# Output projection behind the first token part evicted by ScalarE, its residual added by an accumulating transfer

**Trace summary.** One profiled execution on the slowest core, in us unless ns is written; L12 is line 12 of the kernel. 1 busy time (PEld: TensorE's weight loads), 2 busy tenths in 40 slices (PEclk: granted clock), 3 DMA queues, 4 the chain that ended last, 5 costly groups with the idle time before them and its releaser, 6 DMA issues.

```text
span 1708.6 us, 27311 instructions; the slowest of 8 cores (1695.3 to 1708.6 us)
## 1 busy us (share of the span) xinstructions
PE 1637.6 (96%) x8500; PEld 821.3 (48%) x8500; DVE 926.1 (54%) x1242; ACT 989.3 (58%) x1246; POOL 158.8 (9%) x262
## 2 busy tenths in 40 slices
PE   2999999999999999998996999999999999999999
PEld 1554444445445445443452455555555555555554
DVE  3842122688888887888658533333443444444442
ACT  2643445788888888786445677777754333333331
POOL 0000000111111111114533000000000000000000
PEclk8999999999999999999999999999999999999999
DMA  8927999644644644548977688888845565666562
GB/s 198 282 99 177 280 284 309 153 140 130 157 134 131 160 130 137 147 137 146 257 256 247 233 304 289 291 299 287 295 174 197 191 217 197 220 219 216 197 221 68
DMA packets 62484, 350.65 MB, mean 205 GB/s; under 512 B 7552, under 2 KB 12288, under 8 KB 27648
## 3 DMA queue, kind: packets, MB, share of 16 engines
q1 hardware_dynamic: 39168, 284.71, 48.3%
q0 software_dynamic: 13376, 45.62, 15.0%
q10 hardware_dynamic: 9792, 18.49, 3.0%
HBM read 368.18 MB, written 14.68 MB: 224 GB/s over the span
## 4 chain that ended last, share of the span: by engine, by line
PE 86%; DMA 6%; issue 3%; DVE 3%; ACT 1%; SPq 0%; POOL 0%; DVEq 0%; ACTq 0%; POOLq 0%
PE ps L1441 23%; PE ps L1431 21%; PE ps L1259 18%; PE ps L1235 12%; PE ps L1278 4%; PE ps L1294 4%; DMA AR<-xtr 2%; DMA AR<-w 1%; PE ps L1303 1%; DMA AR<-xg 1%; DMA x2d<-AR 1%; DMA AR<-wvr 1%; PE ps L1223 1%; DVE AR L792 1%; DVE AR L709 1%
## 5 line engine op out<-in xcount | busy, mean ns | idle before, releaser
L792 DVE SCALAR_TENSOR_TENSOR AR<-AR,small 128x2048 bf16<-128x2048 f32 (+1 forms) x132 | 303.6, 2303 | 399.1 <-ACT AR L1118 399.1
L1118 ACT ACTIVATE AR<-AR,small 128x2048 bf16<-128x2048 f32 (+1 forms) x132 | 256.7, 1948 | 288.1 <-PE ps L1441 243.9
L1431 PE MATMUL ps<-AR 128*128 128x384 bf16 (+1 forms) x2048 | 393.1, 355 | 10.0 <-DVE AR L892 5.7
L1259 PE MATMUL ps<-AR 128*128 128x512 bf16 (+1 forms) x1536 | 393.6, 370 | 0.9 <-DVE AR L649 0.9
L1441 PE MATMUL ps<-AR 128*128 128x512 bf16 (+1 forms) x2048 | 387.6, 352 | 1.1 <-ACT AR L1177 1.1
L998 ACT ACTIVATE AR<-AR 128x2048 f32<-128x2048 f32 x128 | 243.9, 1906 | 135.2 <-DMA AR<-w 123.3
L1431 PEld LDWEIGHTS ps<-AR 128*128 128x128 bf16 x2048 | 200.7, 98 | 201.6 <-issue 18.4
L1441 PEld LDWEIGHTS ps<-AR 128*128 128x128 bf16 x2048 | 200.4, 98 | 188.3 <-issue 1.5
L1050 ACT ACTIVATE AR<-ps,small 128x512 bf16<-128x512 f32 (+2 forms) x416 | 250.5, 631 | 67.5 <-PE ps L1278 25.2
L709 DVE TENSOR_TENSOR AR<-AR 128x512 f32<-128x512 bf16 (+3 forms) x384 | 228.1, 594 | 57.0 <-ACT AR L1050 35.8
L1235 PE MATMUL ps<-AR 128*128 128x512 bf16 x1024 | 227.4, 383 | 9.8 <-DMA AR<-wvr 9.8
(11 more groups left out here) (84 smaller groups left out, 807.4 us busy)
## 6 DMA issues: line engine op xcount, KB each, us to landing
AR<-w SPq DMA_DIRECT2D x256, 1024.0 KB, 6.7
AR<-wkq POOLq DMA_DIRECT2D x32, 512.0 KB, 10.8
AR<-xg SPq DMA_DIRECT2D x15, 1024.0 KB, 17.8
AR<-wvr POOLq DMA_DIRECT2D x16, 512.0 KB, 14.6
AR<-wor POOLq DMA_DIRECT2D x16, 512.0 KB, 17.1
AR<-x2d ACTq DMA_DIRECT2D x16, 448.0 KB, 6.0
AR<-xtr POOLq DMA_DIRECT2D x16, 256.0 KB, 3.8
x2d<-AR POOLq DMA_DIRECT2D x16, 256.0 KB, 8.8
```

The costliest lines, as they stand in the source:

```text
L792: inst = v.scalar_tensor_tensor(out=buf, in0=stg(n)[:, o:o + buf.shape[1]], scalar=TC[1 if k < 64 else 2], in1=buf, op0=ALU.is_ge, op1=ALU ...
L1118: inst = s.activation(out=buf, in_=stg(n)[:, o:o + buf.shape[1]], func=AF.Sign, scale=SGN_S, bias=TB[1 if k < 64 else 2])
L1259: inst = t.matmul(bank(qc % 2)[:, 0:w], wt[:, dc * 128:(dc + 1) * 128], L.xt(dc)[:, c0:c0 + w], start=(dc == 0), stop=(dc == 15))
L1431: inst = t.matmul(bank(fbank(f))[:, 0:w], wcol(fc, dc), L.x2n(dc, p), start=(dc == 0), stop=(dc == 15))
```

**Starting point.**

- median of 3 runs: 1708.51 us
- profiled execution: its time; its span (core 7, the slowest): 1710.14 us; 1708.6 us
- spans of cores 0 to 3: 1695.3, 1698.6, 1695.9, 1700.5 us
- spans of cores 4 to 7: 1707.3, 1707.2, 1704.9, 1708.6 us
- core 7 busy: TensorE, VectorE, ScalarE, GpSimd: 1637.6, 926.1, 989.3, 158.8 us
- core 3: output projection's matmuls, first to last start: 530.9 to 682.2 us
- core 3: evictions L837, first to last start: 562.8 to 692.2 us
- core 3: additions L852, last start: 694.0 us
- core 7: output projection's matmuls, first to last start: 777.6 to 908.3 us
- core 7, 888 to 928 us: TensorE busy, VectorE busy: 24.80 of 40, 36.98 of 40 us
- core 3, 575 to 630 us: share of the DMA engines, rate: 0.99, 323 GB/s
- core 3, 630 to 682 us, mean of one: eviction L837, square L1160, addition on GpSimd L620, store issue L611: 605, 518, 1319, 557 ns

**Reference program.**

```python
x = x + attn(layernorm(x)) @ w_out + b_out        # this sum is called x2
q1, q2 = absmean_quant(w1), absmean_quant(w2)     # sign(w) * (|w| >= 0.7 * mean|w|)
x = x + (gelu(layernorm(x) @ q1.T + b1) @ q2.T + b2)
```

**Modification.** From the 17th tile on, ScalarE evicts the PSUM tile with the bias alone into x2's place; GpSimd then issues a transfer that adds the residual from DRAM to it (`accum_op`), and the square, the sum, the store and the sum of squares of tile n run two rounds later, once that transfer has landed. The first 16 tiles stay as they were. The residual's loads ahead of time are gone.

```diff
@@ -285,7 +285,7 @@
            "bfd", "bfa", "ngb", "sc", "ex", "mk", "av", "ac", "hl", "dnm", "dln", "rcd", "ao", "sm"]
         + [f"wo{i}" for i in range(16)] + ["rh0", "rh1", "rh2", "rh3", "rs0", "rs1", "rs2"] + [f"re{i}" for i in range(16)]
         + [f"x2s{i}" for i in range(4)]
-        + ["opm", "opev", "sqc", "a1", "a2", "stm", "lnv", "lna", "nsb", "nrm",
+        + ["opm", "opev", "opea", "xac0", "xac1", "xac2", "xac3", "sqc", "a1", "a2", "stm", "lnv", "lna", "nsb", "nrm",
            "thrv", "thrt", "hs", "sgn", "qf", "f1m", "gel", "f2m", "yev", "xr0", "xr1", "ys0", "ys1"])
 
 
@@ -494,7 +494,8 @@
             obank = lambda n: bank(n if n < 2 else OB[(n - 2) % 7])
             fbank = lambda f: OB[(NC - 2 + f) % 7]
             proj = lambda h, k: (L.kT(h) if C.GRP[k][0] == "k" else L.qT(h))[:, C.GRP[k][1]:C.GRP[k][1] + C.GRP[k][2]]
-            last_ex = {}
+            evd = lambda c: (sem["opev"], c + 1) if c < 16 else (sem["opea"], c - 15)
+            xacc = lambda n: (sem[f"xac{n % 4}"], 16 * ((n - 16) // 4 + 1))
 
             def wcol(k, c):
                 for buf, o in L.wq(k):
@@ -603,22 +604,41 @@
                 if not C.EARLY:
                     for j in range(nr, 16):
                         resid0(j)
-                for n in range(NC):
+
+                def store(n):
                     j, p = n % 16, n // 16
-                    gp.wait_ge(sem["opev"], n + 1)
                     if n >= 4:
                         gp.wait_ge(sem[f"x2s{n % 4}"], 16 * (n // 4))
                     gp.dma_start(out=x2d[j, :, P0[p]:P0[p] + W[p]], in_=L.x2s(j, p)).then_inc(sem[f"x2s{n % 4}"], 16)
-                    if j >= 1:
-                        gp.wait_ge(sem["sqc"], n + 1)
-                        if j == 1 and p >= 2:
-                            gp.wait_ge(sem["stm"], 2 * p - 2)
-                        if j >= 2:
-                            gp.wait_ge(sem["a2"], a2_done(n) - 1)
-                        w = W[p]
-                        acc = L.acc2(p)[:, 0:w]
-                        gp.tensor_tensor(out=acc, in0=L.sq2(0)[:, 0:w] if j == 1 else acc,
-                                         in1=L.sq2(n)[:, 0:w], op=ALU.add).then_inc(sem["a2"], 1)
+
+                def sq_add(n):
+                    j, p = n % 16, n // 16
+                    if j == 0:
+                        return
+                    gp.wait_ge(sem["sqc"], n + 1)
+                    if j == 1 and p >= 2:
+                        gp.wait_ge(sem["stm"], 2 * p - 2)
+                    if j >= 2:
+                        gp.wait_ge(sem["a2"], a2_done(n) - 1)
+                    w = W[p]
+                    acc = L.acc2(p)[:, 0:w]
+                    gp.tensor_tensor(out=acc, in0=L.sq2(0)[:, 0:w] if j == 1 else acc,
+                                     in1=L.sq2(n)[:, 0:w], op=ALU.add).then_inc(sem["a2"], 1)
+                for n in range(NC + 2):
+                    j, p = n % 16, n // 16
+                    if n < NC:
+                        gp.wait_ge(*evd(n))
+                    if n < 16:
+                        store(n)
+                        sq_add(n)
+                        continue
+                    if n < NC:
+                        gp.dma_start(out=L.x2s(j, p), in_=xtr[j, :, P0[p]:P0[p] + W[p]], accum_op=ALU.add
+                                     ).then_inc(sem[f"xac{n % 4}"], 16)
+                    if n >= 18:
+                        gp.wait_ge(*xacc(n - 2))
+                        store(n - 2)
+                        sq_add(n - 2)
 
             def vector_program(v):
                 def stats(i):
@@ -826,15 +846,8 @@
                     w = W[p]
                     v.wait_ge(sem["opm"], n + 1)
                     x2 = L.x2s(j, p)[:, 0:w]
-                    res = x2
-                    if p >= 1 and C.EARLY:
-                        v.wait_ge(sem[f"re{j}"], 16 * p)
-                    elif p >= 1:
-                        v.wait_ge(sem[f"rs{n % 3}"], 16 * ((n - 16) // 3 + 1))
-                        res = L.rsb(n)[:, 0:w]
-                    else:
-                        v.wait_ge(sem[f"rh{j // 4}"], 64)
-                    v.scalar_tensor_tensor(out=x2, in0=obank(n)[:, 0:w], scalar=ccol(BO + j), in1=res,
+                    v.wait_ge(sem[f"rh{j // 4}"], 64)
+                    v.scalar_tensor_tensor(out=x2, in0=obank(n)[:, 0:w], scalar=ccol(BO + j), in1=x2,
                                            op0=ALU.add, op1=ALU.add).then_inc(sem["opev"], 1)
 
                 def x2_add(n):
@@ -843,7 +856,7 @@
                     if j == 0:
                         return
                     w = W[p]
-                    v.wait_ge(sem["opev"], n + 1)
+                    v.wait_ge(*(xacc(n) if p else evd(n)))
                     if j == 1 and p >= 2:
                         v.wait_ge(sem["stm"], 2 * p - 3)
                     if j >= 2:
@@ -886,7 +899,7 @@
                     v.wait_ge(sem["nsb"], 8 * p + e + 1)
                     if e == 0:
                         v.wait_ge(sem["lna"], 2 * p + 2)
-                        v.wait_ge(sem["opev"], 16 * p + 16)
+                        v.wait_ge(*evd(16 * p + 15))
                         if p == NPT - 1:
                             v.wait_ge(sem["a2"], 15 * NPT)
                     v.tensor_tensor(out=L.x2npair(e, p), in0=L.x2pair(e, p),
@@ -900,12 +913,15 @@
 
                 nw = 0
                 for n in range(NC):
-                    op_evict(n)
                     p, i = n // 16 - 1, n % 16
-                    if i >= 1:
-                        x2_add(n - 1)
-                    if i == 15:
-                        x2_add(n)
+                    if n < 16:
+                        op_evict(n)
+                        if i >= 1:
+                            x2_add(n - 1)
+                        if i == 15:
+                            x2_add(n)
+                    elif n >= 18:
+                        x2_add(n - 2)
                     if p >= 0 and i == C.S1 + 1:
                         ln2_mean(p)
                     if p >= 0 and i == C.S2:
@@ -922,6 +938,8 @@
                     for _ in range(C.QV.get(n, 0)):
                         quant(nw)
                         nw += 1
+                x2_add(NC - 2)
+                x2_add(NC - 1)
                 for _ in range(C.QL):
                     quant(nw)
                     nw += 1
@@ -1126,38 +1144,36 @@
                     s.wait_ge(sem["lna"], 2 * p + 1)
                     s.activation(out=rs, in_=rs, func=AF.Exp, scale=-0.5).then_inc(sem["lna"], 1)
 
-                def resid(n):
+                def op_evict_act(n):
                     j, p = n % 16, n // 16
-                    if C.EARLY:
-                        if p == 1 and j == 0:
-                            s.wait_ge(sem["av"], NG)
-                            s.wait_ge(sem["ac"], C.ADDH * H)
-                            s.wait_ge(sem["ao"], ND)
-                        if p >= 2:
-                            s.wait_ge(sem["nrm"], j // 2 + 1)
-                        s.dma_start(out=L.x2s(j, p), in_=xtr[j, :, P0[p]:P0[p] + W[p]]).then_inc(sem[f"re{j}"], 16)
+                    s.wait_ge(sem["opm"], n + 1)
+                    if n == 16:
+                        s.wait_ge(sem["av"], NG)
+                        s.wait_ge(sem["ac"], C.ADDH * H)
+                        s.wait_ge(sem["ao"], ND)
+                    if p == 2:
+                        s.wait_ge(sem["nrm"], j // 2 + 1)
+                    s.activation(out=L.x2s(j, p)[:, 0:W[p]], in_=obank(n)[:, 0:W[p]], func=AF.Identity,
+                                 bias=ccol(BO + j)).then_inc(sem["opea"], 1)
+
+                def square2(n):
+                    if n >= 16:
+                        s.wait_ge(*xacc(n))
                     else:
-                        if n >= 19:
-                            s.wait_ge(sem["opev"], n - 2)
-                        s.dma_start(out=L.rsb(n)[:, 0:W[p]], in_=xtr[j, :, P0[p]:P0[p] + W[p]]
-                                    ).then_inc(sem[f"rs{n % 3}"], 16)
-
-                nw = 0
-                nres = 16
-                for n in range(NC):
-                    s.wait_ge(sem["opev"], n + 1)
-                    if C.EARLY:
-                        while nres < 48 and (n >= nres - 16 + 1 if nres < 32 else n >= 22 + (nres - 32) * 3 // 4):
-                            resid(nres)
-                            nres += 1
-                    else:
-                        while nres < 32 and (n >= 7 + 2 * (nres - 16) if nres < 19 else n >= nres - 3):
-                            resid(nres)
-                            nres += 1
+                        s.wait_ge(*evd(n))
                     if n >= 2:
                         s.wait_ge(sem["a2"], a2_done(n - 2))
                     w = W[n // 16]
                     s.square(out=L.sq2(n)[:, 0:w], in_=L.x2s(n % 16, n // 16)[:, 0:w]).then_inc(sem["sqc"], 1)
+
+                nw = 0
+                for n in range(NC):
```

(14 more changed lines are left out.)

**Predicted.** Cores 0 to 3 were to be bound by the residual transfer's round trip: 613 plus 31 x 3.8 gives 731 us against 694, 37 us later, taken as 27; 1700 + 27 is about 1727 us, range 1704 to 1750.

**Effect.** Run time went up by 1.0%.

The kernel after the change takes 1726.6 and 1727.5 us, against 1708.49 us (median of 6, 1707.61 to 1711.62) before: a ratio of 1.0105, 95% interval [1.0088, 1.0121].

What follows compares the result with a forecast made beforehand.

Steps and rivals of the forecast that it cites:

- the last addition on VectorE: FFN's third step, column sum of x2: its delay moves cores 0 to 3's end one for one, less 8 us slack.
- The pace: Tiles from the 17th on: three pass per transfer latency plus work, (7 + 4.4) / 3 = 3.8 us a tile.
- a latency of 7 us: Residual transfer to landing: 7 us, taken from stores at 8.4 us and loads at 15.0 us, with tiles more spread out.
- 4.4 us of work: Between a landing and the next issue: square 0.52, addition 1.3, issues 2 x 0.56, eviction about 0.5, weight passes about 1.
- who waits: After each eviction, ScalarE and GpSimd both wait for the transfer two tiles back, so three tiles pass per latency plus work.
- one round of VectorE, 3.54 us: Later tiles before the change, core 3: VectorE sets the pace with eviction, sum and normalization every 3.54 us.
- The accumulating issue: GpSimd's work per tile: two issues counted at 0.56 us each within the 4.4 us.
- The start of the stretch: Core 3's 17th tile evicted at about 606 us, from 562.8 for the first at some 2.7 us a tile.
- what is won back: Core 3's last addition 37 us later; PSUM banks and VectorE's faster rounds may win part back, so 27 us taken.
- Cores 4 to 7: They have only 16 tiles with the new transfer and were to end about where they did.
- ScalarE as the evictor: Experiments' rival on the eviction: ScalarE, held by weight passes, is the brake; without transfer cores 0 to 3 stay above 1712 us.
- The lag of two tiles alone: Experiments' rival at both sums: lag makes TensorE wait whatever the transfer; cores 0 to 3 later by 10 us or more.

**Why the prediction came out right, and where its steps did not.**

**The main cause.** After the change, the residual of every tile from the 17th on is brought by a transfer that can start only once the tile is evicted, and VectorE, ScalarE and GpSimd, each in its fixed order, wait for its landing; before, it had been fetched ahead of time. Without that transfer (the residual of those tiles left out) cores 0 to 3 took 1692 us; with it 1722 us; before the change 1697 us. Of the 30 us, 9 come from its being an accumulation: as a plain copy in the same place it left cores 0 to 3 at 1713 us. The kernel before moved the same bytes, ahead of time, and ended at 1697 us, so the traffic by itself is an unlikely cause of the other 21 us.

**What TensorE loses.** It was said that the last addition on VectorE delays the end of cores 0 to 3 one for one. So it was: on core 3 the matmul that waits for it moved by 21.5 us and the span by 21.2 us, on core 2 by 31.0 and 30.0 us. TensorE's waits for the sums went from 8.5 to 31.9 us on core 3. Most of what was added, 15.7 us, came at the sum of the second part and not at the last one, a wait that the prediction did not name; the last addition sets the end all the same.

**The pace.** 3.8 us a tile were forecast from a latency of 7 us and 4.4 us of work; 3.66 us were measured, with a median landing of 7.3 us. The size holds, and so does its shape: with the plain copy the mean landing fell by 1.5 us and the pace to 3.18 us, by a third of that. The step that fell short is who waits. It was said that ScalarE and GpSimd wait, two tiles behind, and that three tiles pass per latency because of it. If that had been the whole of it, moving those two to four tiles behind would have freed the pace; it stayed at 3.55 us, with cores 0 to 3 at 1728.6 us. VectorE waited for the same landings, 33.2 us on core 3 after the change, and the prediction had left this out. With VectorE alone left two tiles behind, its normalization started late, and ScalarE waited 21.6 us for the variance that VectorE computes in it (7.1 us after the change). Only with VectorE's sum four tiles behind as well did cores 0 to 3 come down, to 1712.8 us, with 3.22 us a tile.

The pace before the change was misread. It was taken from one round of VectorE, 3.54 us; over all 32 tiles on core 3 it was 3.01 us. So the 22.3 us by which the last addition moved add up from 20.2 us of pace (113.4 against 93.3 us from the first to the last eviction), less 4.8 us because the first eviction came earlier, plus 7.0 us because the last addition came 8.8 us after the last eviction instead of 1.8 us. The 0.60 us taken off VectorE brought no pace. Its additions took 1035 ns in the mean on core 3 (594 to 722 us) against 783 ns before; the transfers explain little of that, since without them it was 995 ns. What stretches them was not isolated.

**The accumulating issue** was priced like the store's, 0.56 us. Its record is longer, 0.88 us (median), but GpSimd's next instruction starts 0.58 us after it, so the price was right. That the transfer accumulates shows in its landing instead, 7.3 us against 5.9 us for a plain copy, and costs cores 0 to 3 9 us. The 7 us of the forecast contain this without naming it: they were a choice, made from loads and stores that do not accumulate.

**The start of the stretch and what is won back.** The 17th tile was put at 606 us by a uniform pace; on core 3 ScalarE evicts it at 594.1 us. So the last addition came at 716.3 us and not at 731, 22 us late and not 37. Against that, 10 us were taken off as won back by the PSUM banks and by faster rounds; only 1 us was. These two errors, 15 and 9 us, partly cancel: core 3, for which the sum was made, ended at 1721.7 us. The slowest core is another than reckoned, core 2 with 30 us of delay from 1695.9 us, not core 3 with 27 us from 1700 us. That 1727 us meets the 1726.6 and 1727.5 us measured so closely is therefore luck in part.

**Cores 4 to 7** were to end about where they did. They ended 4.6 us later (1707.3 to 1711.9 us), and on core 7 the wait for the last sum was 8.0 us, against 2.2 us: that matmul moved by 2.2 us, the span by 2.0 us. In return TensorE no longer waited for VectorE's evictions there, which had cost it 7.3 us before; one wait of 3.9 us for an eviction of ScalarE remained.

**Rivals that fell.** ScalarE as the evictor is no brake: it evicts in the kernel without the transfer too, where cores 0 to 3 took 1692 us. The lag of two tiles alone, put into the kernel before, cost cores 0 to 3 3.6 us.

**What stays open.** Why an accumulating transfer lands later was not tested. With the plain copy and all followers four tiles behind, cores 0 to 3 took 1705.8 us and TensorE still waited 15.2 us for the sums on core 3; where the rest over 1692 us comes from was not isolated. That kernel moves the residual's bytes as well, and the one without the transfer (1692 us) does not. Both rest on two executions each.

**What to carry to other kernels.**

Work moved off a busy engine must not put a round trip to DRAM between the producer and its followers: a load of known data held nobody up here while it was issued before the tile was there, though it took 13.5 us to land; chained behind the tile, a landing of 7.3 us set the pace. A deeper pipeline helped only when every in-order engine that touches the tile was moved back; one that stayed shallow kept the loss, here 14 to 16 us, as ScalarE waits for VectorE's results too. And ask first which fixed point (here the sum over a part) waits for the last tile: that is where latency shows one for one.

**What the runs showed of the hardware.**

An accumulating transfer of 128 x 384 float32 from DRAM into SBUF landed after 7.3 us against 5.9 us for a plain copy of the same shape (medians on core 3, from the start of the issue). The record of its issue on GpSimd is longer, 0.88 us (median) against 0.55 us, but overlaps the next instruction, which starts after 0.58 us against 0.55 us: a recorded duration on this engine is not always time that it is held. The software queue on core 3, 594 to 710 us, after the change (packets, MB, share of the 16 engines' time):

```profile
q0 software_dynamic: 6010, 11.18, 44.1%
```

and with the plain copy:

```profile
q0 software_dynamic: 4160, 12.78, 32.8%
```

Fewer bytes in more packets took more of the engines' time. Before the change the residual came over ScalarE's queue; the accumulating one runs on the software queue, issued by GpSimd. The Trainium skill, DMA: Bandwidth & Descriptors, section SWDGE vs HWDGE vs iDMA, says that accumulating in a transfer is open to GpSimd's software path alone; the trace agrees as far as it goes, since every accumulating transfer was issued by GpSimd on this queue, and no run here tried another queue.

VectorE's additions of two SBUF tensors took longer beside GpSimd's. With ScalarE and GpSimd four tiles behind, one form on core 3 ran in 0.56 us at 622.56 us, while GpSimd was idle, and in 2.12 us at 629.55 us, while GpSimd added from 629.61 us on. GpSimd's own addition averaged 1573 ns there, against 1056 ns where all three followers stood four tiles behind a plain copy. The Trainium skill, SBUF — State Buffer, section Who interferes with whom, says that a VectorE instruction with two SBUF inputs contends with a GpSimd instruction that reads SBUF; the stretched times here agree with it, though no run took GpSimd's additions away to show it by itself.
